# Eight x tiles requested first, residual and row sum in one VectorE instruction, and second moments on ScalarE

### What does this kernel compute?

```python
def layer(x):                       # x: (8, 2048, 1024) float32
    x = x + attn(layernorm(x))
    return x + ffn(layernorm(x))

def attn(x):                        # its input is also its residual
    M = (rms_norm(x) @ W_m.T).reshape(B, T, 256, 2, 2)
    M = M / max(frobenius_norm(M), 1e-6)
    S = prefix_products(M)          # S[t] = M[t] @ ... @ M[0]
    h = (S @ v_vec).reshape(B, T, 512)
    return x + out_scale * (h @ W_proj.T)

def ffn(x):
    return tanh(x @ weight @ aux_weight1 @ aux_weight2 + bias)
```

### What was edited?

Eight x tiles are asked for at the start; three of them lie in the memory of the tree's nodes. w_proj and the scale come before w3 and w2, and w1 no longer waits for the fold, which moves ahead of the first chunk's tree. The residual's scaling, the addition of the projection and the row sum become one VectorE instruction; the shift of the residual is added in the last addition. For chunks 0 to 2 ScalarE takes the second moment with Square and an accumulated sum. The tree stops at level 7, and its top is walked one node after another. The tanh results get buffers of their own, and the first chunk's last additions lie inside the last down sweep.

```diff
+TOP = 7
...
+        xe = at("xe", [3, 1024], F32, node_r)
+        th = [at(f"th{c}", [4, 1024], F32, r)
+              for c, r in enumerate((d_r, abcd_r, sq_r, d_r))]
...
-            for j in range(XR):
+            for j in range(8):
                 load_x(j)
-            for j in range(NT - XR):
-                e.wait_ge(xn_ready, j + 1)
-                load_x(j + XR)
+            for j in range(8, NT):
+                e.wait_ge(xn_ready, j - 7 if j < 8 + XR else j - XR + 1)
+                load_x(j)
...
+            e.dma_start(out=wpx, in_=wp_d).then_inc(wp_in, 16)
+            e.dma_start(out=scaleb, in_=sb_d).then_inc(wp_in, 16)
             e.dma_start(out=w3, in_=w3_d).then_inc(w3_in, 16)
             e.dma_start(out=w2t, in_=w2_d).then_inc(w2_in, 16)
             e.wait_ge(bias_rows, 3)
-            e.dma_start(out=wpx, in_=wp_d).then_inc(wp_in, 16)
-            e.dma_start(out=scaleb, in_=sb_d).then_inc(wp_in, 16)
-            e.wait_ge(folded, 4)
             e.dma_start(out=w1t, in_=w1_d).then_inc(w1_in, 16)
...
             def up_sweep(c, between):
-                for lv in range(1, 10):
+                if c == 0:
+                    e.wait_ge(xn_ready, 8)
+                for lv in range(1, TOP + 1):
                     combine(lv, c, between)
 
             def down_sweep(c, between):
...
-                top = state(9)
-                wait_own(e.tensor_copy(top, carry))
-                wait_own(products(node_tmp(9),
-                                  node(9, c).rearrange("p (i k) u -> p i k u", i=2),
-                                  top, 2))
-                wait_own(row_sums(carry, node_tmp(9)))
-                for lv in range(9, 1, -1):
+                top = state(TOP).rearrange("p i (h u) -> p i h u", h=2)
+                mats = node(TOP, c).rearrange("p (i k) (h u) -> p i k h u", i=2, h=2)
+                tmp = node_tmp(TOP)[:, :, 0:2]
+                last = (512 >> TOP) - 1
+                wait_own(e.tensor_copy(top[:, :, :, 0], carry))
+                for u in range(last + 1):
+                    wait_own(e.tensor_tensor(
+                        tmp.rearrange("p (i k) h -> p i k h", i=2), mats[:, :, :, :, u],
+                        top[:, :, :, u].unsqueeze(1).broadcast_to([128, 2, 2, 2]),
+                        OP.mult))
+                    wait_own(row_sums(top[:, :, :, u + 1] if u < last else carry, tmp))
+                for lv in range(TOP, 1, -1):
...
             def add_projection(c, k):
-                q = pair("proj", c, k)
-                e.wait_ge(resid, 4 * c + k + 1)
+                q, j = pair("proj", c, k), 4 * c + k
+                x2_halves = x2[c][:, k, :].rearrange("p (f n) -> p f n", f=2)
+                e.wait_ge(x2_in[j], 16)
                 wait_full(e, q)
-                e.tensor_tensor(x2[c][:, k, :].rearrange("p (f n) -> p f n", f=2),
-                                x2[c][:, k, :].rearrange("p (f n) -> p f n", f=2),
-                                ps[q % 4][:, :, :], OP.add).then_inc(pair_free[q % 4], 1)
...
+                e.scalar_tensor_tensor(
+                    x2_halves, x2_halves, sr[:, j:j + 1], ps[q % 4][:, :, :],
+                    OP.mult, OP.add,
+                    accum_out=sum2[:, j:j + 1]).then_inc(pair_free[q % 4], 1)
...
             def finish(c, k):
+                j = 4 * c + k
                 wait_evac(e, pair("ffn", c, k))
-                e.tensor_tensor(x2[c][:, k, :], x2[c][:, k, :], th[:, k, :],
-                                OP.add).then_inc(y_ready, 1)
-
+                e.scalar_tensor_tensor(x2[c][:, k, :], x2[c][:, k, :], b1[:, 0, j:j + 1],
+                                       th[c][:, k, :], OP.add, OP.add).then_inc(y_ready, 1)
...
+            fold()
             sum_squares(0)
             normalise(0)
             up_sweep(0, between_moments_1(8))
-            variances_1(8, 12)
             sum_squares(1)
             shifts_1(8, 12)
-            fold()
             down_sweep(0, between_moments_1(12))
...
             up_sweep(1, between_additions(0))
+            means_2(0)
             sum_squares(2)
-            down_sweep(1, between_moments_2(0))
-            variances_2(0, 4)
+            down_sweep(1, None)
             normalise(2)
-            shifts_2(0, 4)
             up_sweep(2, between_additions(1))
+            means_2(1)
             sum_squares(3)
-            down_sweep(2, between_moments_2(1))
-            variances_2(4, 8)
+            down_sweep(2, None)
             normalise(3)
-            shifts_2(4, 8)
-            up_sweep(3, between_additions_and_moments(2))
-            variances_2(8, 12)
-            shifts_2(8, 12)
-            for k in range(4):
-                finish(0, k)
-            down_sweep(3, None)
-            for k in range(4):
+            up_sweep(3, between_additions(2))
+            means_2(2)
+            down_sweep(3, between_outputs)
+            for k in range(4):
+                add_projection(3, k)
+                moments_2(3, k)
                 finish(1, k)
...
-            def residual(c, k):
+            def deviations_2(c, k):
                 j = 4 * c + k
-                e.wait_ge(x2_in[j], 16)
-                e.wait_ge(res_scales, j + 1)
-                e.activation(x2[c][:, k, :], x2[c][:, k, :], AF.Identity,
-                             bias=b1[:, 0, j:j + 1],
-                             scale=sr[:, j:j + 1]).then_inc(resid, 1)
...
+                e.wait_ge(means2, 4 * c + 4)
+                wait_xn(c, k)
+                e.activation(xn[:, k, :], x2[c][:, k, :], AF.Square,
+                             bias=negm[:, j:j + 1], accum_out=acc2[:, j:j + 1])
```

More of the change, by code:

```diff
@@ L90, in build_nc @@
         w23 = at("w23", [8, 1024], BF16, c_r)
-        wpx = at("wpx", [4, 1024], F32, d_r)
+        wpx = at("wpx", [4, 1024], F32, c_r)
         w1t = at("w1t", [8, 1024], BF16, d_r)
@@ L101, in build_nc @@
         xr = at("xr", [XR, 1024], F32, xr_r)
-        th = at("th", [4, 1024], F32, d_r)
+        xe = at("xe", [3, 1024], F32, node_r)
+        th = [at(f"th{c}", [4, 1024], F32, r)
+              for c, r in enumerate((d_r, abcd_r, sq_r, d_r))]
         bias_f = at("bias_f", [1024], F32, d_r)
@@ L115, in build_nc @@
         mv1 = small("mv1", [NT, 2])
-        mv2 = small("mv2", [NT, 2])
-        vare = small("vare", [2, NT])
+        mv2 = small("mv2", [4, 2])
+        eps = small("eps", [2])
         logs = small("logs", [2, NT])
@@ L121, in build_nc @@
         sr = small("sr", [NT])
-        var2 = small("var2", [NT])
+        sum2 = small("sum2", [NT])
+        negm = small("negm", [NT])
+        acc2 = small("acc2", [NT])
         logs2 = small("logs2", [NT])
@@ L144, in state, with x1 @@
             return states[:, off:off + n].rearrange("p (c n) -> p c n", c=2)
+        def x1(j):
+            if j < XR:
+                return xr[:, j, :]
+            if j < 8:
+                return xe[:, j - XR, :]
+            return xr[:, (j - 8) % XR, :]
         def sem(name):
             return stack.enter_context(nc.semaphore(name))
-        x_in = [sem(f"x_in{s}") for s in range(XR)]
+        x_in = [sem(f"x_in{j}") for j in range(NT)]
         x2_in = [sem(f"x2_in{j}") for j in range(NT)]
@@ L175, in build_nc @@
         scanned = sem("scanned")
[L176 to L179, removed]
+        means2 = sem("means2")
+        consts = sem("consts")
         y_ready = sem("y_ready")
@@ L193, in load_x @@
             def load_x(j):
-                e.dma_start(out=xr[:, j % XR, :],
-                            in_=x_d[128 * j:128 * (j + 1), :]).then_inc(x_in[j % XR], 16)
+                e.dma_start(out=x1(j),
+                            in_=x_d[128 * j:128 * (j + 1), :]).then_inc(x_in[j], 16)
             def load_x2(c):
@@ L346, in tensor_program @@
             weight_product("w123", w1t, w23, 4, 8)
+            e.wait_ge(consts, 3)
             e.wait_ge(bias_rows, 3)
@@ L365, in split_bias @@
             def split_bias():
-                e.memset(ones[:, :], 1.0)
-                wait_own(e.memset(rows[:, :], 0.0))
                 e.wait_ge(bias_in, 16)
@@ L381, in moments_1 @@
                 if part == 0:
-                    e.wait_ge(x_in[j % XR], 16 * (j // XR + 1))
-                    e.bn_stats(bn6[:, j % 4, 0:6], xr[:, j % XR, 0:512])
+                    e.wait_ge(x_in[j], 16)
+                    e.bn_stats(bn6[:, j % 4, 0:6], x1(j)[:, 0:512])
                 elif part == 1:
-                    wait_own(e.bn_stats(bn6[:, j % 4, 6:12], xr[:, j % XR, 512:1024]))
+                    wait_own(e.bn_stats(bn6[:, j % 4, 6:12], x1(j)[:, 512:1024]))
                 else:
[L387 to L393, removed]
+                    e.bn_aggr(mv1[:, j, :], bn6[:, j % 4, :]).then_inc(moments1, 1)
             def shifts_1(lo, hi):
@@ L437, in combine @@
                 multiplied = next(own_steps)
-                if between and lv >= 4:
-                    between(2 * (lv - 4))
+                if between and lv >= 2:
```

(156 more changed lines are left out.)

### Where does the old version spend its time?

One profiled execution on the slowest core, in us unless ns is written; L12 is line 12 of the kernel. 1 busy time (PEld: TensorE's weight loads), 2 busy tenths in 40 slices (PEclk: granted clock), 3 DMA queues, 4 the chain that ended last, 5 costly groups with the idle time before them and its releaser, 6 DMA issues.

```text
span 330.4 us, 3609 instructions; the slowest of 8 cores (327.1 to 330.4 us)
## 1 busy us (share of the span) xinstructions
PE 234.8 (71%) x1056; PEld 104.3 (32%) x1056; DVE 237.8 (72%) x440; ACT 153.7 (47%) x172; POOL 5.1 (2%) x13
## 2 busy tenths in 40 slices
PE   0127860259994799708299699498986993799993
PEld 0013420114442444303034344143432441244431
DVE  1348210259989704999898999898999978996772
ACT  0651810564525921039615959016596019324481
POOL 4001000000000000000000000000000000000000
PEclk9999995559999599967879899789997998599999
DMA  5999998960000899200160004630714006852387
GB/s 148 219 231 219 185 190 201 346 222 0 2 0 1 172 163 270 96 0 0 10 248 0 2 0 95 162 126 0 254 36 94 0 0 244 140 225 63 64 275 267
DMA packets 25523, 41.03 MB, mean 124 GB/s; under 512 B 18112, under 2 KB 18112, under 8 KB 24992
## 3 DMA queue, kind: packets, MB, share of 16 engines
q1 hardware_dynamic: 23808, 29.37, 29.5%
q0 software_dynamic: 1296, 11.01, 17.7%
q10 hardware_dynamic: 400, 0.43, 0.5%
HBM read 36.60 MB, written 8.39 MB: 136 GB/s over the span
## 4 chain that ended last, share of the span: by engine, by line
DVE 50%; DMA 20%; issue 12%; ACT 7%; PE 7%; DVEq 1%; ACTq 1%; SPq 0%
DMA xr<-x 19%; DVE nodes L431 13%; DVE nodes L441 7%; DVE abcd L420 5%; PE ps L318 5%; DVE nodes L448 5%; DVE bn L519 3%; DVE sq L412 3%; ACT xn L633 2%; DVE bn L517 2%; DVE x L510 2%; DVE sq L414 1%; DVE bn L385 1%; DMA xnT<-xn 1%; DVE x L562 1%
## 5 line engine op out<-in xcount | busy, mean ns | idle before, releaser
L277 PE MATMUL ps<-xnT,weh 128*128 128x512 bf16 x256 | 62.8, 410 | 8.7 <-ACT xnT L640 8.7
L318 PE MATMUL ps<-w,xnT 128*128 128x512 bf16 x256 | 60.6, 392 | 1.5 <-DMA xnT<-xn 1.5
L261 PE MATMUL ps<-ident_sb,xn 128*128 128x128 bf16 x128 | 13.1, 269 | 46.5 <-ACT xn L633 45.1
L301 PE MATMUL ps<-wpb,hxy 128*128 128x512 bf16 x128 | 32.6, 417 | 14.9 <-ACT abcd L655 10.4
L383 DVE BATCH_NORM_STATS2 bn<-xr 128x6 f32<-128x512 f32 x16 | 11.1, 692 | 43.0 <-DMA xr<-x 42.8
L277 PEld LDWEIGHTS ps<-xnT,weh 128*128 128x128 bf16 x256 | 26.3, 104 | 43.7 <-issue 18.4
L288 PE MATMUL ps<-w,w1t 128*128 128x512 bf16 x128 | 32.6, 422 | 10.6 <-DVE x L510 10.6
L668 ACT ACTIVATE w<-ps 128x1024 bf16<-128x1024 f32 x16 | 16.4, 1023 | 47.3 <-PE ps L288 47.3
L318 PEld LDWEIGHTS ps<-w,xnT 128*128 128x128 bf16 x256 | 25.5, 100 | 34.7 <-issue 6.2
L288 PE MATMUL ps<-w,w2t 128*128 128x512 bf16 x128 | 28.9, 388 | 0.0
L431 DVE TENSOR_TENSOR nodes<-nodes 128x1024 f32<-128x1024 f32 (+7 forms) x64 | 24.4, 420 | 3.3 <-DVE bn L385 0.3
(11 more groups left out here) (61 smaller groups left out, 245.8 us busy)
## 6 DMA issues: line engine op xcount, KB each, us to landing
xr<-x SPq DMA_DIRECT2D x16, 512.0 KB, 18.8
x<-x SPq DMA_DIRECT2D x16, 512.0 KB, 7.3
y<-x SPq DMA_DIRECT2D x16, 512.0 KB, 3.5
weh<-w_scan POOLq DMA_DIRECT2D x4, 512.0 KB, 20.5
w<-w POOLq DMA_DIRECT2D x1, 2048.0 KB, 39.9
w2t<-w_t POOLq DMA_DIRECT2D x1, 2048.0 KB, 54.2
wpx<-w_proj POOLq DMA_DIRECT2D x1, 2048.0 KB, 33.3
w1t<-w_t POOLq DMA_DIRECT2D x1, 2048.0 KB, 19.8
```

Of the source, the lines that this page charges most:

```text
L261: mm = e.matmul(ps[q % 4][:, g // 4, 128 * (g % 4):128 * (g % 4 + 1)], xn[:, k, 128 * g:128 * (g + 1)], ident[:, :], start=(g % 4 == 0), s ...
L277: mm = e.matmul(ps[q % 4][:, h, :], weh[:, 2 * ei + h, g, :], xnT[c % 2][:, g, :], start=(g == 0), stop=(g == 7))
L301: mm = e.matmul(ps[q % 4][:, f, :], hxy[:, i, 128 * k:128 * (k + 1)], wpb[:, i, 512 * f:512 * (f + 1)], start=(i == 0), stop=(i == 3))
L318: mm = e.matmul(ps[q % 4][:, f, :], xnT[c % 2][:, g, 128 * k:128 * (k + 1)], w123[:, g, 512 * f:512 * (f + 1)], start=False, stop=(g == 7))
```

### How fast was the old version?

| | us |
|---|---|
| time, median of 3 runs | 333.73 (333.08 to 334.29) |
| the profiled execution's own time | 331.95 |
| its span, slowest core | 330.4 |
| VectorE (DVE) busy | 237.8 (72%) |
| TensorE (PE) busy | 234.8 (71%) |
| ScalarE (ACT) busy | 153.7 (47%) |
| largest shares of the chain that ended last | DVE 50%, DMA 20% (xr<-x 19%), issue 12% |

### What did the forecast say?

The prediction took transfers, then VectorE, to bound the kernel, with TensorE's floor not far below. Terms of 11 + 12 + 16 + 4 = 43 us, cut to 41 for new waits, gave 293 us, range 279 to 313.

### Faster or slower?

Change in run time: -8.8%.

The changed kernel takes 304.58 us (303.50 to 305.44, 3 runs) against 333.73 us: a ratio of 0.9125, 95% interval 0.9071 to 0.9179, or 29.2 us less. Some executions fall into a slower state at a lower granted clock; the ratios in this document leave them out, the medians in us count all. The profiled execution's slowest core spans 301.9 us.

A forecast was written before the change was run, and what follows sets the result against it.

The forecast's parts named there:

- VectorE's first wait: Before the first sum of squares: eight x tiles queued at once land sooner, eighth near 43 us; 11 us gained.
- The second wait: Wait of 19.16 us ending at 128.2: x tiles come earlier, w1 no longer loads beside the last three; 12 us gained.
- The strongest way to a slower end: At the start: early x tiles crowd out weights, fold waits until 69 us, weight products late; end near 340 us, slower 0.04.
- The second moments: On VectorE's chain before the last projection: 24 of 32 row statistics leave, 16.4 us; with aggregates and tree levels, 16 counted.
- the first chunk's last additions in the gaps of the last down sweep: In VectorE's last down sweep: these additions now fill its gaps, about 4 us gained.
- new waits: Between engines: allowance for waits the change might add, by which the sum of 43 us was lowered to 41.
- what follows the last projection hardly changes: At the kernel's end: about 30 us of TensorE and stores after the last projection stay nearly the same.
- Residual, addition and row sum in one instruction: On VectorE: the combined residual and row sum instruction should cost what the addition did.

### Why was the prediction right in its range and 12 us too low?

Differences between kernels are given here by their ratios to the kernel before, which was run again beside the later ones (334.2 and 335.93 us): the difference of two ratios times 333.73 us. The lead is the time by which the changed kernel reaches the same point earlier.

**The main cause of the 29 us is the order of the transfers.** With the x loads, the weights' order and the fold put back as they were, all else changed, the kernel took 328.96 us, a ratio of 0.984 to the kernel before instead of 0.9125: 23.8 us of the gain are lost, and the first chunk is done at 140.99 us, as before (141.28), and not at 113.50. How much each of the three gives was not measured.

**VectorE's first wait, for the first eight x tiles, was expected to give 11 us, and the first sum of squares came 14.8 us earlier.** The eighth tile had been expected near 43 us and landed by some 41 (asked for at 6.5, at most 34.7 us under way); its statistics start at 44.04 without a wait, against 58.78. The fold was expected to hold the first sum of squares until its operands came near 50 us. They were there sooner (w_proj was asked for at 3.76 and landed 33.8 us later, the scale at 4.28 and 36.6 later), and the fold ran from 46.72 to 51.3 while ScalarE still prepared the squares.

**The second wait, for the last x tiles, was expected to give 12 of its 19 us and gave 12.9** (19.16 to 6.28 us). Before the change w1 was asked for at 109.66 and took 19.8 us beside the last three x tiles; now it is asked for at 43.04. That agrees with the reason given, that w1 no longer loads beside them, though w1 was not moved alone. VectorE's waits for x tiles fell from 42.8 to 15.6 us in all.

**The strongest way to a slower end did not come about**: that the early x tiles crowd out the weights, so that the fold waits until the chain's first squares (66.92 us before the change, and not the 69 of the prediction). The weights did come later: w3 and w2 took 50.1 and 63.7 us from issue to landing, against 39.9 and 54.2. But w2 was there at 69.0, and its product starts at 70.51 with no wait in front of it.

**The second moments, 24 of 32 row statistics moved to ScalarE for 16 us expected, were sized rightly for the chunks that bind on VectorE.** With those of two chunks back on VectorE the kernel took 315.94 us, 10.9 more, and the cycle from one chunk's sum of squares to the next was 48.6 us as before the change, against 42.7. TensorE, busy for 38.8 of 43 us, is close but does not bind there yet.

**For the third chunk's moments, part of the 16 us, and the first chunk's last additions in the gaps of the last down sweep, for which 4 us were counted, nothing was gained.** The prediction put all this on VectorE's chain up to the last projection, and that does not hold for the last chunk. The lead is 39.6 us when the normalising of the last chunk's matrices starts and 39.4 when the last projection starts. VectorE now waits 14.0 us for that projection's result, where it waited 0.4 before. The limit had moved to ScalarE, whose squares for the third chunk start at 232.13 though their means are there at 224.8, because two tanh stand ahead of them. Behind that was SyncE: with the squares moved ahead its turn still stood in line after a store that waits for VectorE, and was issued at 239.84 though the first tile was ready at 234.5. The squares moved ahead alone gave 2.6 us, with an interval that overlaps the changed kernel's. Squares first and the turns ahead of the first chunk's stores together gave 6.5 us (288.45 against 295.71 us, both with the second chunk's additions in their old place).

**Up to the last projection the sum was nearly met, in part by luck.** There the lead is 39.4 us where 43 were counted, or 41 with 2 kept back for new waits. At the first chunk's end it was 27.8, where 23 were counted for the two waits; what follows up to the last projection gave the other 11.6, where 20 were counted. The two misses cancel in part.

**The step that failed is the sentence that what follows the last projection hardly changes.** From its start to the end were 36.5 us before and 47.4 after, a loss of 10.9 for which only the 2 us for new waits were set aside. The change puts the second chunk's last additions between those of the last chunk. SyncE works through its instructions in order, and the second chunk's stores, which wait for these additions, stand ahead of the last chunk's turns. So a tile that was ready at 263.3 was turned from 274.59 on, and TensorE stood for 8.9 us. With those additions alone put back, that stretch took 36.0 us (256.75 to 292.7) and the kernel 295.71 us, a ratio of 0.8788 or 11.2 us less, which is nearly the whole miss and close to the forecast's own ratio, 293 / 333.73 = 0.878. That the queue held the turns, and not VectorE's longer loop, is shown by the kernel with only SyncE's turns moved ahead of the stores: the stand was gone and the last tanh began 10.7 us earlier. That kernel still took 299.71 us: 12 stores then drained behind the turns, and its end came 9.8 us after the last addition, against 3.0 with the additions put back.

Where such a wait takes place is told by the Trainium skill, "DMA: Bandwidth & Descriptors", section "Anatomy of one DMA — SWDGE (gpsimd) path": DMA engines do not wait on semaphores, and a DMA's wait happens on the sequencer that issues it, before dispatch. The trace agrees: the turn was issued 11.3 us after its tile was ready, once the addition that the store ahead of it waits for had ended at 274.02.

**Residual, addition and row sum in one instruction do not quite cost what the addition did**: 1275 ns and 83 ns for reading the sum, against 1217 ns, 2.3 us over 16 tiles. The last addition, which now adds the residual's shift too, takes 1282 ns against 1218, another 1.0 us. VectorE's groups after, by form (count | busy us, mean ns | idle before):

```profile
L520 DVE SCALAR_TENSOR_TENSOR x<-x,sr,ps 128x1024 f32<-128x1024 f32 x16 | 20.4, 1275 | 14.0 <-PE ps L310 14.0
...
L520 DVE DVE_READ_ACCUMULATOR x<-x,sr,ps 128x1 f32 x16 | 1.3, 83 | 0.0
```

The separate read is what the Trainium skill states, "VectorE: DVE Perf Modes", section "Two Vector instructions with no wait between them": an operation that also writes out its accumulator is two instructions. The trace agrees: 16 reads beside 16 operations.

What stays open: the three parts undone one by one (the loads with the fold, the second moments of two chunks, the second chunk's late additions) account for 23.8 + 10.9 - 11.2 = 23.5 of 29.2 us. The rest was not taken apart, and the parts need not add up.

### What carries over to other kernels?

When work moves within one engine's order, ask of each semaphore it raises which queue waits for it, and what stands behind that wait in the same queue. A store that waits ahead of an urgent transfer can cost as much as a slow transfer, and moving the store back can leave the drain at the end; here it was best to let the producer run earlier, in an engine's idle time. A sum of savings along one engine holds only while that engine binds; at each later stage the next limit has to be read again.

### What did the runs show that was not expected?

A stand of TensorE cost more than its length. In the changed kernel's windows (length, PE, PEld, DVE, ACT and POOL busy, granted clock, DMA share, GB/s) behind the stand of 8.9 us:

```profile
278.50:284.80 6.30, 6.27 (x17) 2.29 (x18) 1.60 (x2) 0.00 (x0) 0.00 (x0) 0.57 1.04 303
284.80:296.50 11.70, 11.64 (x54) 5.06 (x52) 3.86 (x3) 3.07 (x3) 0.00 (x0) 1.00 0.45 180
```

The granted clock is 0.57 on average over the first 16 matmuls, mostly the lower of its two levels (1.2 and 2.4 GHz), and they take 6.25 us; the next 16 run at 1.00 and take 3.62. Behind the other stand for a turn, of 5.0 us, the clock was 0.57 too and the first 16 took 6.27. So each of the two cost TensorE some 2.6 us on top. Where the turns came ahead of the stores and the stand was gone, the last chunk's first 16 took 3.62 us.

Stores at the very end were dearer than expected: with 12 of them behind the turns, 21.4 us passed from the first one's issue to the end of the span, at 339 and then 254 GB/s on this core, 9.8 us of it after the last addition.
